# Layer 2 of a macaron block: an earlier choice of experts for the second half, six scatters a sequence, and the shared jobs split five and eleven

## The diff under test

Layer 0 is left as it is. In layer 1:

- Five shared jobs come first instead of seven, eleven last instead of nine. Routed jobs have the indices 5 to 24 and 25 to 44.
- POOL scatters six times a sequence in the retention's last eight, three before `apply_gates` and three behind it. 48 of the 64 are issued there, 16 after it.
- The statistics of tile 14 are taken in the retention's last operations on DVE (`late_stats_of`, between two updates), those of tile 15 behind job 0. `row_scale` of the two stands ahead of scatters 48 and 52.
- ACT writes tiles 14 and 15 behind jobs 0 and 1 (`RESTORED` begins with them), each `shifted` is computed in the same job, PE turns them behind jobs 1 and 2 and scores them behind jobs 2 and 3.
- The second half's choice runs in jobs 3 to 9: 5, 8, 1, 18 and 18 steps in jobs 3, 4, 6, 8 and 9; count in job 5, place in job 7.

```diff
--- before.py
+++ after.py
@@ -45,15 +45,15 @@
 ROUTE, PLACE = 12, 42
 HALF_TILES = TILES // 2
 UP_SETS, STAGES = 3, 3
-TURN_AT, SPLIT_AT = 3, 4
-COUNT_AT, PLACE_AT = (14, 8), (16, 10)
-ROUTING_STEPS = ({12: 7, 13: 6, 15: 1, 17: 12, 18: 12, 19: 12}, {6: 7, 7: 6, 9: 1, 11: 12, 12: 12, 13: 12})
-SHARED_FIRST = (TILES, 7)
+TURN_AT, SPLIT_AT = (3, 1), 4
+COUNT_AT, PLACE_AT = (14, 5), (16, 7)
+ROUTING_STEPS = ({12: 7, 13: 6, 15: 1, 17: 12, 18: 12, 19: 12}, {3: 5, 4: 8, 6: 1, 8: 18, 9: 18})
+SHARED_FIRST = (TILES, 5)
 BESIDE = (HALF_TILES, TILES - 2)
-RESTORED = (8, 9, 14, 15, 10, 11, 12, 13)
+RESTORED = (14, 15, 8, 9, 10, 11, 12, 13)
 LATE_SEQS, LATE_BY = 28, 4
 LATE_COUNT, LATE_PLACE, LATE_SCATTER = 21, 22, 24
-LATE_EACH = 4
+LATE_EACH = 6
 LATE_FIRST = LATE_EACH * (SEQS - LATE_SCATTER)
 LATE_STEPS = {**{(20, p): 2 for p in range(6)}, (20, 6): 1, (21, 6): 1, (22, 2): 1, (22, 6): 2, (22, 7): 4, (23, 0): 4, (23, 1): 4,
               (23, 2): 4, (23, 3): 3, (23, 4): 3, (23, 5): 2, (23, 6): 2, (23, 7): 3}
@@ -384,7 +384,7 @@
         place_rows(pe, 0)
 
     def tensor_between(pe, layer, i):
-        t = BESIDE[layer] + i - TURN_AT
+        t = BESIDE[layer] + i - TURN_AT[layer]
         if BESIDE[layer] <= t - 1 < TILES:
             score_rows(pe, layer, t - 1)
         if BESIDE[layer] <= t < TILES:
@@ -576,7 +576,7 @@
             for j in range(SUB):
                 act.activation(xn_rows(SUB * t + j), x[:, SUB * t + j, :], ACT.Identity, bias=shifted[t % 2][:, j:j + 1],
                                scale=rstd[t % 2][:, j:j + 1]).then_inc(xn_done, 1)
-        t = BESIDE[layer] + i - TURN_AT - 1
+        t = BESIDE[layer] + i - TURN_AT[layer] - 1
         if BESIDE[layer] <= t < TILES:
             take_turned(act, layer, t)
         if layer == 0 and 1 <= i - SPLIT_AT < EX:
@@ -698,14 +698,15 @@
         dve.tensor_tensor(down_lo[:, e, :], stage[e % STAGES][:, HID:], down_hi[:, e, :].bitcast(F32), ALU.subtract).then_inc(w_lo_done, 1)
 
     def vector_between(dve, layer, i, routing):
-        t = BESIDE[layer] + i
+        t = BESIDE[layer] + i + layer
         if t < TILES:
             row_stats(dve, layer, t)
-        if BESIDE[layer] < t <= TILES:
-            dve.wait_ge(rstd_done, nth_beside(layer, t))
-            if t > BESIDE[layer] + 2:
-                dve.wait_ge(xn_done, SUB * (t - 2))
-            dve.scalar_tensor_tensor(shifted[(t - 1) % 2][:], mv[(t - 1) % 2][:, :, 0], -1.0, rstd[(t - 1) % 2][:], ALU.mult, ALU.mult)\
+        t = BESIDE[layer] + i - (1 - layer)
+        if BESIDE[layer] <= t < TILES:
+            dve.wait_ge(rstd_done, nth_beside(layer, t) + 1)
+            if t >= BESIDE[layer] + 2:
+                dve.wait_ge(xn_done, SUB * (t - 1))
+            dve.scalar_tensor_tensor(shifted[t % 2][:], mv[t % 2][:, :, 0], -1.0, rstd[t % 2][:], ALU.mult, ALU.mult)\
                .then_inc(shift_done, 1)
         if layer == 0 and 2 <= i - SPLIT_AT < EX + 1:
             split_weights(dve, i - SPLIT_AT - 1)
@@ -913,6 +914,11 @@
             for _ in range(LATE_STEPS[b, p]):
                 next(routing, None)
 
+    def late_stats_of(dve, b):
+
+        if b == SEQS - 2:
+            row_stats(dve, 1, BESIDE[1])
+
     def vector_resume(dve):
 
         known = TB * LATE_SEQS - HALF
@@ -1023,8 +1029,8 @@
         for k in ks:
             if q == 0 and k % 5 == 3 and k // 5 < HALF_TILES:
                 row_scale(pool, layer, HALF_TILES + k // 5)
-            if q == 2 and k in (LATE_FIRST + 1, LATE_FIRST + 5):
-                row_scale(pool, layer, BESIDE[1] + (k > LATE_FIRST + 1))
+            if q == 2 and k in (LATE_FIRST, LATE_FIRST + 4):
+                row_scale(pool, layer, BESIDE[1] + (k > LATE_FIRST))
             pool.indirect_dma_start(m["x_slot_rows"][half], slots_of(half, k), xn_rows(half * HALF + k // 2), None)\
                 .then_inc(scattered[half], 16)
 
@@ -1059,7 +1065,7 @@
             "vector_preset": vector_preset, "vector_route": vector_route, "vector_gates": vector_gates, "combine": combine,
             "vector_jobs": vector_jobs, "pool_route": pool_route, "pool_scatter": pool_scatter, "pool_gather": pool_gather,
             "gathers": gathers, "late_turn": late_turn, "late_score": late_score, "late_place": late_place, "late_cleared": late_cleared,
-            "late_placed": late_placed, "late_take": late_take, "late_vector": late_vector, "late_pool": late_pool,
+            "late_placed": late_placed, "late_take": late_take, "late_vector": late_vector, "late_stats_of": late_stats_of, "late_pool": late_pool,
             "vector_resume": vector_resume}
 
 
@@ -1633,6 +1639,7 @@
         norm_denominator(seqs - 1)
         norm_power(seqs - 1)
         update(seqs - 2)
+        late["late_stats_of"](dve, seqs - 2)
         norm_apply(seqs - 1, 1)
         update(seqs - 1)
```

## The program it belongs to

```python
x = x + 0.5 * ffn(layernorm(x))
x = x + retention(layernorm(x))      # per sequence of 256 rows, 16 heads
x = x + 0.5 * ffn(layernorm(x))

def ffn(xf):
    shared = gelu(xf @ Wfc_s + bfc_s) @ Wproj_s + bproj_s          # 128 -> 512 -> 128
    topk_p, topk_i = top_k(softmax(xf @ Wr), 2)                    # 2 of 8 experts
    gate = scatter(topk_p / topk_p.sum())
    routed = sum(gelu(xf @ Wfc[e] + bfc[e]) @ Wproj[e] * gate[:, e] for e in range(8))
    return shared + routed
```

## Where the time went without the edit

| what | us |
|---|---|
| median of 3 runs (lowest, highest) | 1525.97 (1521.84, 1527.25) |
| the profiled execution, its own time | 1527.64 |
| its span, first to last instruction | 1524.7 |
| PE busy, of the span | 1325.3 (87%) |
| DVE busy | 1097.2 (72%) |
| ACT busy | 1005.4 (66%) |
| POOL busy | 935.2 (61%) |

### Its profile

How to read it: one execution, slowest core, us unless ns; L and a number is a source line. 1 busy time by engine, 2 the same in 40 slices (tenths; PEclk the granted TensorE clock), 3 DMA queues, 4 the chain that set the end, 5 groups by cost and what they waited for, 6 DMA issues and landing times.

```text
span 1524.7 us, 31261 instructions
## 1 busy us (share of the span) xinstructions
PE 1325.3 (87%) x10776; PEld 1022.1 (67%) x10776; DVE 1097.2 (72%) x2353; ACT 1005.4 (66%) x1860; POOL 935.2 (61%) x772
## 2 busy tenths in 40 slices
PE   5798799989996799999999999997599976999970
PEld 5576677778785467666676666666477855887850
DVE  5777776656886688888889787855377653788872
ACT  1476477868884477777776657765478864888630
POOL 2388507863664388888755558884802883567376
PEclk9999999999998699999999989997899987999985
DMA  9614437656673554554534334411145754677122
GB/s 287 175 37 162 143 111 220 209 167 200 194 216 102 175 177 137 158 155 154 151 117 135 120 111 153 157 47 39 50 141 159 225 157 125 196 227 206 49 71 76
DMA packets 204989, 224.54 MB, mean 147 GB/s; under 512 B 17824, under 2 KB 159520, under 8 KB 204832
## 3 DMA queue, kind: packets, MB, share of 16 engines
q1 hardware_dynamic: 146208, 167.98, 36.0%
q0 software_dynamic: 16384, 33.59, 7.4%
q10 hardware_dynamic: 42240, 20.98, 4.6%
HBM read 132.29 MB, written 90.19 MB: 146 GB/s over the span
## 4 chain that ended last, share of the span: by engine, by line
PE 41%; POOL 9%; issue 6%; DVE 6%; ACT 3%; DMA 1%; ACTq 0%; POOLq 0%; DVEq 0%; SPq 0%
POOL x_slots L1028 7%; PE psum L1225 7%; PE psum L1245 6%; PE psum L1260 6%; PE psum L1301 2%; PE psum L474 2%; PE psum L1196 2%; PE psum L493 1%; PE psum L494 1%; PE psum L495 1%; PE psum L476 1%; PE psum L475 1%; ACT ffn_h L617 1%; PE psum L1292 1%; POOL ring L1054 1%
## 5 line engine op out<-in xcount | busy, mean ns | idle before, releaser
L1054 POOL DMA_INDIRECT ring<-y_slots,slot x256 | 281.6, 1100 | 193.8 <-DMA y_slots<-ffn_y_rows 79.9
L963 DVE TENSOR_TENSOR ffn_h_lo<-ffn_h,ffn_h_hi 128x1024 fp32r<-128x1024 f32 x224 | 274.5, 1225 | 7.8
L1028 POOL DMA_INDIRECT x_slots<-ffn_xn_late,slot x128 | 157.1, 1228 | 156.4 <-DVE slot L873 118.1
L953 DVE TENSOR_TENSOR ffn_x_lo<-psum,ffn_x_hi 128x512 fp32r<-128x512 f32 x112 | 77.2, 689 | 210.7 <-ACT ffn_x_hi L592 210.3
L617 ACT ACTIVATE ffn_h<-psum,ffn_w_up 128x512 f32<-128x512 f32 (+1 forms) x384 | 214.8, 616 | 18.8 <-PE psum L476 14.3
L1402 ACT ACTIVATE ret_absed<-ret_masked 128x1536 f32<-128x1536 f32 x128 | 190.0, 1484 | 1.5 <-PE psum L1260 0.4
L1663 POOL TENSOR_TENSOR ret_ssum<-ret_ssum,ret_power 128x32 f32<-128x32 f32 x32 | 173.7, 5429 | 23.2 <-DVE ret_ssum L1571 23.1
L1028 POOL DMA_INDIRECT x_slots<-xn_early,slot x128 | 147.5, 1152 | 61.8 <-issue 33.6
L1547 DVE TENSOR_TENSOR ret_masked<-psum,ret_mask 128x512 f32<-128x512 f32 x256 | 174.0, 680 | 14.6 <-PE psum L1225 11.6
L1396 ACT ACTIVATE ret_masked<-psum 128x256 f32<-128x256 f32 x256 | 97.3, 381 | 127.8 <-DVE ret_masked L1547 127.5
L961 DVE CAST ffn_h_hi<-ffn_h 128x1024 fp32r<-128x1024 f32 x224 | 155.4, 694 | 7.1 <-PE psum L495 6.9
(11 more groups left out here) (198 smaller groups left out, 3122.8 us busy)
## 6 DMA issues: line engine op xcount, KB each, us to landing
ffn_w_up<-up_rows SPq DMA_DIRECT2D x96, 514.0 KB, 4.3
qk_copies<-ret_parts SPq DMA_DIRECT2D x128, 256.0 KB
ret_qk<-qk_copies SPq DMA_DIRECT2D x32, 1024.0 KB, 5.3
ffn_xj<-x_slots SPq DMA_DIRECT2D x80, 256.0 KB, 4.2
y_slots<-ffn_y_rows ACTq DMA_DIRECT2D x80, 256.0 KB
x_slots<-ffn_y_rows SPq DMA_DIRECT2D x40, 256.0 KB, 4.0
up_rows<-ffn_w_down SPq DMA_DIRECT2D x8, 512.0 KB, 4.1
ring<-y_slots,slot POOLq DMA_INDIRECT x256, 3.1
```

The costliest lines, as they stand in the source:

```text
L963: dve.tensor_tensor(h_lo[s][:], buf[:], h_hi[s][:].bitcast(F32), ALU.subtract).then_inc(lo_done, 1)
L1028: pool.indirect_dma_start(m["x_slot_rows"][half], slots_of(half, k), xn_rows(half * HALF + k // 2), None)\
L1054: pool.indirect_dma_start(ring[:, k % G_RING, :], None, m["y_slot_rows"][half], slots_of(half, k % BLOCKS))\
```

## Forecast, written ahead of the run

Layer 1 was taken to hang on POOL, by when its three lists begin. First routed turn -9.4 (retention's 13.1 included), first half -10.3, rest +2.8: -16.9, span 1524.7 to 1507.8, median 1509 us, range 1499 to 1520.

## Timing with the edit

Change in run time: -1.2%.

The changed kernel takes 1506.92 us (median of 4 runs, 1504.06 to 1511.65) against 1526.61 for the kernel before (4 runs): ratio 0.9879, 95% interval 0.9842 to 0.9916. The forecast was 1509 us and faster.

A forecast was written before the change was run, and what follows sets the result against it.

The forecast's parts named there:

- The retention: Last eight sequences: sixteen more scatters at 1.36 cost POOL 21.8 us; waits absorb 8.7, so 13.1 longer (11.5 to 16.4).
- The price of 1.57: Retention: a scatter could cost as much as beside the jobs, making the lengthening 16.4 and the sum 3.3 us worse.
- Jobs 0 to 4: Layer 1's first jobs: ACT's two waits, 10.3, plus turn and scores, 1.6, add 11.9 us (3 to 15).
- The first half's routed jobs: From job 5's turn to job 25's: 154.7 us instead of 165.0, so -10.3, PE still waiting 12.8.
- The rest: Second half to the last gather: eight more gathers beside jobs at 1.61 instead of 1.26 add 2.8 us.
- Hidden scatters (1): Rival: the retention hides the scatters, only some 5 of the 13.1 us come out; 1501 us, chance 0.12.
- hidden waits of ACT (2): Rival: ACT's waits in the first jobs are hidden, job 5's rows are the bound; 7 us better, 1502, chance 0.10.
- slow scatters in the second half (3): Rival: the second half's scatters take 1.56 + 0.30 each, 18 us on top; 1527, no change, chance 0.10.
- The clock (4): Rival: PE's clock falls in the retention's late sequences; above 1533 us at 0.78, 1548 at 0.70; chance 0.05.

The follow-up runs named there:

- half the root: The changed kernel with POOL's root in the retention taken over 16 of the 32 columns; 1495.17 us in one run.
- the mended change: The changed kernel with tiles 14 and 15 written a job later and tile 15's row_scale behind 12 scatters instead of 4; 1499.81 us, 0.9819 to before.
- the one with the slots later: The changed kernel with the choice's last 36 steps in jobs 10 and 11 instead of 8 and 9; 1519.30 us in one run.
- the split: Five shared jobs first and eleven last; alone on the kernel before it took 1541.25 us, ratio 1.0124.
- the early choice: The changed kernel with four scatters a sequence and seven shared jobs first, keeping early statistics and choice; 1494.82 us (0.9815), again 1495.49 (0.9805).

## Review

### Why the prediction was right, point by point

**The retention: right, with some luck in its size.** Forecast 13.1 us, measured 12.6. A scatter costs 1.25 instead of 1.36, in all 20.0 instead of 21.8, and POOL's waits of 8.7 us were used up. That alone would give 11.3. Another 1.5 come from a term that the prediction has at nothing: POOL's small power behind the statistics (L1653) takes 1.09 us on the mean instead of 0.71, and there are four. In three of the four it begins just behind an operation of DVE, and takes 1.21 or 1.22:

```profile
922.32 0.68 DVE L1583 TENSOR_TENSOR ret_r_sb<-ret_r_sb,ret_ssum 128x512 f32<-128x512 f32 x1
...
922.35 1.22 POOL L1653 TENSOR_TENSOR ret_rstd<-ret_veps,ret_half_neg 128x2 f32<-128x2 f32 x1
```

The fourth begins 0.07 us ahead of it and takes 0.71; with half the root, where POOL waits again, the mean is 0.71 too. That DVE's operation is the cause was not tested. The sequence is 17.34 us (17.5 forecast). Tile 14's statistics are hidden as forecast: DVE still stands 1.14 us for the root behind them. The price of 1.57, which the Trainium skill's rule on the port shared with VectorE (SBUF — State Buffer, the section on the two separate sides) could have brought, did not come: the mean with six scatters is 1.02, below the 1.06 with four. That half a root gives the time back shows that POOL's list sets the retention's length.

**Jobs 0 to 4: right in kind; the close number is partly luck.** 43.5 us from job 0 to job 5, forecast 44.3. ACT's waits are 5.7 and 5.2 (5.9 and 4.4 forecast). That they cost PE most of their length is shown by the mended change: 33.5 us. Of the 10.0 between them 0.8 is the scores of tile 15, which stand ahead of job 5's turn in the changed kernel and behind it in the mended one. So 9.2 are for the waits and 1.9 for turn and scores, against 10.3 and 1.6. Job 5 had no wait for its load, as forecast. But the same lists took longer in other executions. The changed kernel, the changed kernel again and the one with the slots later, from job 0's turn to job 5's:

```profile
1050.99:1094.49 43.50, 32.74 (x148) 26.13 (x149) 21.61 (x38) 23.76 (x45) 21.66 (x17) 0.89 0.22 70
...
1051.37:1097.38 46.01, 35.24 (x149) 28.07 (x150) 21.65 (x38) 24.02 (x45) 21.06 (x17) 0.80 0.21 66
...
1050.08:1097.54 47.46, 36.71 (x149) 29.18 (x149) 21.63 (x38) 24.03 (x45) 21.05 (x17) 0.78 0.20 64
```

ACT's waits are the same there (11.0 to 11.4), but the granted clock is 0.78 to 0.80 instead of 0.89. So with the clock the waits cost between 9 and some 13 us. 47.5 is 15.1 above the 32.4 of before: that is the prediction's upper end, 15 if PE's clock falls in the waits, and not its 11.9.

**The first half's routed jobs: right in kind, too small in size.** Forecast -10.3, measured 151.5 - 165.0 = -13.5 (-12.6 in the changed kernel again). The three terms of the forecast add up to 154.4, not to its 154.7. The term that was mis-sized most is the slowed scatter at 1.57: the 63 issues from the first to the last took 95.4, 1.51 each, not 97.6. The 64 scatters before already cost that, 77.0 and 19.2 of issue; by taking the price of the 51 slow ones for nearly all I set it too high. The slots came 50.6 behind job 5 (51.6 forecast), and PE needed 143.7, not 141.9, so it waited 7.85 instead of 12.8.

**The rest: right.** From the second half's first turn to the last gather 249.7 instead of 247.8 us: +1.9, forecast +2.8. The 64 gathers alone take 94.9 to 95.0 us in the kernels with eleven jobs last, and 91.6 to 92.6 in those with nine.

From S0 the change thus gives -10.7 - 13.5 + 1.9 = -22.3 where -16.9 were forecast. The changed kernel run again gives -17.5 on the same count, so the size is not known better than to some 5 us. The medians differ by 19.7: the profiled execution of the changed kernel lies 2.2 below its median, that of the kernel before 1.0 above.

**The rivals.** Hidden scatters (1) are out by job 0, hidden waits of ACT (2) by 43.5 us, slow scatters in the second half (3) by 1.51. The clock (4) is out too: it stays at 1.00 with PE waiting 1.45 of every 17.34 us. The Trainium skill, TensorE: Matmul & The Clock Gate, Part 1, says that the slow clock is the default and that activity releases it. This stretch is no counterexample, but it shows that waits in every sequence, of this size, do not bring the slow clock.

**What the prediction did not say.** It adds up stages of the whole change and never asks what each of the three parts is worth. The parts don't add up. Alone the scatters gain 10.0 us at the last gather (612.0 to 602.0), the split loses 14.3, the early choice gains 29.5 to 32.1; together they give 17.5 to 22.3, less than the early choice by itself. With the choice early, job 27's rows are there almost when PE comes, so PE's own time counts from job 0 on: a retention 12.6 us longer is then paid in full (16.1 to 18.7 at the last gather), and taking two shared jobs away from in front of the second half opens its wait again. The two losses do not add up either: with the early choice, the scatters alone or the split alone end at 598.6 and 596.8, both together at 589.7 to 594.5, neither at 579.9 to 582.5. Once one of them is there, the other costs nothing that these runs can tell.

### What to carry to other kernels

When a wait for rows disappears because they come earlier, stop there: jobs moved out of its cover and work pushed onto the next-busiest engine are still paid for, and they have to be tried against the early rows alone. A step that waits on an in-order engine can cost the engine behind it most of its length (here 9.2 of 11.0 us), and more where the clock falls; swapping it with work that is ready, so that what it needs has a job more, gave 9 to 12 us here together with one `row_scale` put behind scatters that were ready. Count what such a move does to every list: DVE's splits of h and tile 15's statistics stood ahead of `shifted` and so held up ACT's rows, and through `row_scale` the same statistics held up twelve scatters on POOL.

### What the runs showed of the hardware

A power on POOL goes by its columns: 5.42 us for 128x32 and 2.90 for 128x16, so some 0.16 a column; 0.72 for 128x2 (L1052) lies on the same line.

Two waits of PE of 4.9 and 3.0 us in the first jobs went with a granted clock of 0.89 in one execution and 0.78 to 0.80 in others of the same lists, and with 2.5 to 4.0 us more time. Waits of 1.24 and 0.21 us in a sequence of 17.34 us of the retention left it at 1.00.

An operation of DVE with both inputs in SBUF stretched from 0.69 to 1.69 us where it began beside POOL's gates, once in this trace. POOL's timeline and DVE's in the changed kernel:

```profile
1037.14 1.25 POOL L1665 TENSOR_TENSOR ret_r_sb<-ret_r_sb,ret_gates 128x512 f32<-128x512 f32 x1
```

```profile
1037.26 1.69 DVE L1583 TENSOR_TENSOR ret_r_sb<-ret_r_sb,ret_ssum 128x512 f32<-128x512 f32 x1 [5.93 <-POOL ret_ssum L1670]
...
1045.85 0.69 DVE L1583 TENSOR_TENSOR ret_r_sb<-ret_r_sb,ret_ssum 128x512 f32<-128x512 f32 x1 [1.14 <-POOL ret_ssum L1670]
```

POOL's operation ends at 1038.39 and DVE's at 1038.95, as if DVE had begun its 0.69 us about when POOL was done. The Trainium skill (SBUF — State Buffer, the section on the two separate sides) says that the pair of ports is held exclusively for a whole instruction; these rows agree with it.
